# One quantization group of 16 tiles in place of two of 8, down weights quantized a whole output block at a time, and 32 weight slices quantized during attention

## The diff under test

The 22 inner tiles are grouped as 16, 4 and 2 and no longer as 8, 8, 4 and 2; for a group of 16 the transposes and the joining of maxima drop out, and the two small steps that are left work on 128 values. There are thus 24 units of down weights and not 32, and 48 units of hidden activations and not 64. The down weights of an output block are loaded and stored in one transfer each, to one of two buffers of 2,816 values a partition, which overlie the three buffers of slices and the sums of the layer norms. They begin once the last gate or up slice is stored, at the earliest in step 8 of the feed-forward part, and are all to be quantized before the first down stage. Attention quantizes 32 gate and up slices and not 26. The assumed costs get an entry for 16 tiles, and the list starts the feed-forward part as 8 us late and not 0.

```diff
--- before.py
+++ after.py
@@ -27,7 +27,7 @@
 SQ_BASE = 2.0 ** 22 * 83 / 64
 
 
-NGROUPS = ((0, 8, 0), (8, 8, 1024), (16, 4, 2048), (20, 2, 2560))
+NGROUPS = ((0, 16, 0), (16, 4, 2048), (20, 2, 2560))
 
 FFN = (("G", 2), ("G", 3), ("D", 2), ("G", 0), ("D", 3), ("G", 1), ("D", 0), ("D", 1))
 
@@ -151,7 +151,7 @@
 EARLY_FIRST = 5
 EARLY_PIECES = (3, 3, 3, 3, 3, 3, 3, 0)
 PIECE_US = (2.0, 1.5, 1.9, 1.3, 1.3, 1.3)
-N_BEFORE = 26
+N_BEFORE = 32
 
 
 def place_pieces(load):
@@ -236,6 +236,8 @@
         nt = NGROUPS[u[2]][1]
     elif u[0] == "w" and u[1] >= NG:
         nt = D_UNITS[u[1] - NG][2]
+    if nt == 16:
+        return 6.8 if u[0] == "w" else 8.0, 7.5
     return 1.9 + 0.38 * nt, 0.3 + 0.43 * nt
 
 
@@ -245,7 +247,7 @@
     for k in range(NPRE, NG):
         todo.append((max(k // 2 - 3, 0), 0, ("w", k)))
     for k in range(NG, len(WUNITS)):
-        todo.append((SEQ_AT["D", 2, 0] + D_UNITS[k - NG][0] - 3, 0, ("w", k)))
+        todo.append((SEQ_AT["D", 2, 0] + D_UNITS[k - NG][0] - 3, 8, ("w", k)))
     for kind, c in FFN:
         if kind == "G":
             for g, (t0, nt, _) in enumerate(NGROUPS):
@@ -257,7 +259,7 @@
         todo.append((SEQ_AT["G", 1, 0] - 3, SEQ_AT["G", 3, NHC - 1] + 3, ("x", 1, tq)))
     todo.sort(key=lambda x: x[0])
     work, order, done = {}, [], {}
-    late, tail = 0.0, None
+    late, tail = 8.0, None
     for i, s in enumerate(SEQ):
         room = 12.8 if s[0] == "G" else 17.2
         if O_STEP <= i < O_STEP + 8:
@@ -282,6 +284,8 @@
             tail = len(QU) + len(order) - 1 if free else None
         work[s] = here
     assert not todo and tail is None
+    assert all(done["w", k] < SEQ_AT["D", 2, 0] - 1 for k in range(NG, len(WUNITS)))
+    assert all(done["w", k] >= 8 for k in range(NG, len(WUNITS)))
     return order, work, done
 
 
@@ -291,6 +295,7 @@
 W_ORDER = [u[1] for u in QU if u[0] == "w"]
 assert W_ORDER == list(range(len(WUNITS)))
 W_V = {u: i + 1 for i, u in enumerate([v for v in QU if v[0] == "w"])}
+J16 = min(j for j, u in enumerate(QU) if u[0] == "h" or (u[0] == "w" and u[1] >= NG))
 X_V = {u: i + 1 for i, u in enumerate([v for v in QU if v[0] == "x"])}
 H_V = {u: i + 1 for i, u in enumerate([v for v in QU if v[0] == "h"])}
 
@@ -372,6 +377,8 @@
     W_t = [tile3(30720 + i * 1024, 8, 128) for i in range(3)]
     wv_t = tile3(33792, 8, DKV)
     U_t = [mem[:, 35840 + i * 1024:35840 + (i + 1) * 1024] for i in range(3)]
+    UD_t = [mem[:, o:o + DI] for o in (35840, 39936)]
+    sd_t = [mem[:, o:o + 1024].bitcast(BF16) for o in (38912, 42752)]
     sq_t = [mem[:, 38912 + i * 512:38912 + (i + 1) * 512].bitcast(BF16) for i in range(2)]
     acc1 = tile3(39936, 2, 512)
     acc2 = tile3(40960, 2, 512)
@@ -432,6 +439,8 @@
     u_in = [sem(f"u_in{i}") for i in range(3)]
     u_out = [sem(f"u_out{i}") for i in range(3)]
     ud_in = [sem(f"ud_in{i}") for i in range(3)]
+    dd_in = [sem(f"dd_in{i}") for i in range(2)]
+    dd_out = [sem(f"dd_out{i}") for i in range(2)]
     ud_out = [sem(f"ud_out{i}") for i in range(3)]
     xn_out = [sem(f"xn_out{i}") for i in range(2)]
     xn_in = [sem(f"xn_in{i}") for i in range(2)]
@@ -511,18 +520,18 @@
         return 8 if k < NG else D_UNITS[k - NG][2]
 
     def u_flat(k):
-        return U_t[k % 3][:, 0:u_size(k) * 128]
+        if k < NG:
+            return U_t[k % 3]
+        oc, t0, nt = D_UNITS[k - NG]
+        return UD_t[oc % 2][:, t0 * 128:(t0 + nt) * 128]
 
     def by_tile(flat, nt):
 
         return flat.rearrange("p (m i) -> p m i", i=nt)
 
     def u_dram(k, quantized):
-        if k < NG:
-            w, hc = GU_UNITS[k]
-            return ((wgq, wuq) if quantized else (wg_d, wu_d))[w][hc, :, :]
-        oc, t0, nt = D_UNITS[k - NG]
-        return (wdq if quantized else wd_d)[oc, :, t0 * 128:(t0 + nt) * 128]
+        w, hc = GU_UNITS[k]
+        return ((wgq, wuq) if quantized else (wg_d, wu_d))[w][hc, :, :]
 
     def own(k):
 
@@ -539,7 +548,7 @@
 
     def sq_view(j):
         nt = q_view(QU[j])[1]
-        flat = sq_t[j % 2][:, 0:nt * 128]
+        flat = (sq_t if j < J16 else sd_t)[j % 2][:, 0:nt * 128]
         return by_tile(flat, nt) if QU[j][0] == "w" else flat.rearrange("p (i m) -> p i m", m=128)
 
     def over(t, j):
@@ -624,9 +633,9 @@
                     if di == 0:
                         sp.wait_ge(pj_pe, len(PJ))
                         sp.wait_ge(nm_v, 4 * len(LN))
-                    if c == FFN[0][1]:
-                        for k in range(NG + 4 * oc, NG + 4 * oc + 4):
-                            sp.wait_ge(ud_out[k % 3], 16 * own(k))
+                    if di < 2:
+                        for i in range(2):
+                            sp.wait_ge(dd_out[i], 16 * 4)
                     if di >= 2:
                         sp.wait_ge(dn_pe, di - 1)
                     sp.dma_start(out=DW[di % 2], in_=wdq[oc, :, :]).then_inc(d_in[di % 2], 16)
@@ -698,13 +707,28 @@
                 gp.wait_ge(u_out[k % 3], 16 * own(k - 3))
             gp.dma_start(out=u_flat(k), in_=u_dram(k, False)).then_inc(ud_in[k % 3], 16)
 
-        for k in range(NPRE, NPRE + 3):
+        def load_down(oc):
+            if oc > 1:
+                gp.wait_ge(dd_out[oc % 2], 16 * (oc // 2))
+            gp.dma_start(out=UD_t[oc % 2], in_=wd_d[oc, :, :]).then_inc(dd_in[oc % 2], 16)
+
+        for k in range(NPRE, min(NPRE + 3, NG)):
             load_unit(k)
-        for k in range(NPRE, len(WUNITS)):
+        for k in range(NPRE, NG):
             gp.wait_ge(u_v, k + 1)
             gp.dma_start(out=u_dram(k, True), in_=u_flat(k)).then_inc(ud_out[k % 3], 16)
-            if k + 3 < len(WUNITS):
+            if k + 3 < NG:
                 load_unit(k + 3)
+        for k in range(NG - 3, NG):
+            gp.wait_ge((ud_out if k >= NPRE else u_out)[k % 3], 16 * own(k))
+        load_down(0)
+        gp.wait_ge(nm_v, 4 * len(LN))
+        load_down(1)
+        for oc in range(8):
+            gp.wait_ge(u_v, NG + 3 * oc + 3)
+            gp.dma_start(out=wdq[oc, :, :], in_=UD_t[oc % 2]).then_inc(dd_out[oc % 2], 16)
+            if oc < 6:
+                load_down(oc + 2)
 
 
     def pe_prog(pe):
@@ -1030,7 +1054,9 @@
         def squares(j):
             view, nt = q_view(QU[j])
             ac.wait_ge(qv_v, j + 1)
-            if j >= 2:
+            if j == J16:
+                ac.wait_ge(qn_v, j)
+            elif j >= 2:
                 ac.wait_ge(qn_v, j - 1)
             ac.activation(sq_view(j), view, AF.Square,
                           scale=SQ_SCALE).then_inc(qs_a, 1)
@@ -1160,8 +1186,11 @@
             view, nt = q_view(u)
             if u[0] == "w" and u[1] < NPRE:
                 ve.wait_ge(u_in[u[1] % 3], 16 * own(u[1]))
+            elif u[0] == "w" and u[1] < NG:
+                ve.wait_ge(ud_in[u[1] % 3], 16 * own(u[1]))
             elif u[0] == "w":
-                ve.wait_ge(ud_in[u[1] % 3], 16 * own(u[1]))
+                oc = D_UNITS[u[1] - NG][0]
+                ve.wait_ge(dd_in[oc % 2], 16 * (oc // 2 + 1))
             elif u[0] == "x" and u[1] < 2:
                 ve.wait_ge(xn_in[u[1]], 16)
             ve.drain()
@@ -1171,6 +1200,12 @@
         def scales(j):
             nt = q_view(QU[j])[1]
             pn = 16 // nt
+            if nt == 16:
+                ve.drain()
+                ve.tensor_scalar(bm[j % 2], m0, R6, 1e-12, ALU.mult, ALU.max)
+                ve.drain()
+                ve.reciprocal(rs, bm[j % 2])
+                return
             ve.drain()
             ve.transpose(m1, m0)
             ve.drain()
@@ -1184,11 +1219,12 @@
             u = QU[j]
             view, nt = q_view(u)
             pn = 16 // nt
-            ve.drain()
-            ve.transpose(rs.rearrange("p (b k) -> p b k", k=pn),
-                         rg[:, 0:128 // pn].unsqueeze(2).broadcast_to([128, 128 // pn, pn]))
-            ve.transpose(bm[j % 2].rearrange("p (b k) -> p b k", k=pn),
-                         mg[:, 0:128 // pn].unsqueeze(2).broadcast_to([128, 128 // pn, pn]))
+            if nt < 16:
+                ve.drain()
+                ve.transpose(rs.rearrange("p (b k) -> p b k", k=pn),
+                             rg[:, 0:128 // pn].unsqueeze(2).broadcast_to([128, 128 // pn, pn]))
+                ve.transpose(bm[j % 2].rearrange("p (b k) -> p b k", k=pn),
+                             mg[:, 0:128 // pn].unsqueeze(2).broadcast_to([128, 128 // pn, pn]))
             if u[0] == "x" and u[1] >= 2:
                 ve.wait_ge(pj_pe, max(PJ_NO["Q", u[1], 7], PJ_NO["V", u[1], 3]) + 1)
             ve.drain()
```

## The computation

```python
def fp4_quant_dequant(x):            # blocks of 16 along the last dim
    xb = x.reshape(shape[:-1] + (shape[-1] // 16, 16))
    scale = jnp.maximum(jnp.max(jnp.abs(xb), axis=-1, keepdims=True) / 6.0, 1e-12)
    idx = jnp.searchsorted(_MID, jnp.abs(xb / scale))
    return (_GRID[idx] * jnp.sign(xb / scale) * scale).reshape(shape)
...
def fp4_linear(x, w):
    return jnp.einsum('bsk,nk->bsn', fp4_quant_dequant(x), fp4_quant_dequant(w))
...
x = L0_attn_x                        # (8, 2048, 1024)
xn = _layernorm(x, axis=-1)
s = _L0_attn_ref(xn, ...)            # 16 query heads, 4 key/value heads, causal, layer norm, Wo
gate = fp4_linear(xn, w_gate)        # inner dimension 2816
y = fp4_linear(xn, w_up)
g = _silu(fp4_linear(jax.nn.silu(gate) * y, w_down))
return x + s * g
```

## The kernel as it stood

| | |
|---|---|
| time of three runs, median (range) | 3382.36 us (3376.51 to 3383.63) |
| profiled execution: time, span of slowest core | 3379.97 us, 3378.4 us |
| spans of the 8 cores | 3364.4 to 3378.4 us, granted clock 0.988 to 0.990 |
| TensorE (PE) busy / its weight loads (PEld) | 3231.1 us (96%) / 1857.8 us |
| VectorE (DVE), ScalarE (ACT), GpSimd (POOL) busy | 1896.7 us (56%), 882.6 us (26%), 146.1 us |
| 600 to 900 us, in attention: PE, DVE, ACT busy | 282.34, 196.42, 158.28 us of 300 |
| 1500 to 1600 us, start of the feed-forward part: PE, DVE busy | 92.54, 84.76 us of 100, clock 0.95 |
| 2400 to 3200 us: PE busy | all 800 us, DVE 43 to 86 us in each 200 us |
| DVE passes over 128x1024 float32 of one unit | maximum 1,539 ns on average, four further passes 1,225 ns each |
| its small steps at 8 tiles | 312, 286, 195, 553, 311 and 270 ns; the 553 ns is a reciprocal over 64 values, which takes 353 over 32 and 253 over 16 |
| weight loads of TensorE in the down steps | 313 ns median, 195 ns least (128x128) |

### Profiler output for the unedited kernel

One profiled execution on the slowest core, in us unless ns is written; L12 is line 12 of the kernel. 1 busy time (PEld: TensorE's weight loads), 2 busy tenths in 40 slices (PEclk: granted clock), 3 DMA queues, 4 the chain that ended last, 5 costly groups with the idle time before them and its releaser, 6 DMA issues.

```text
span 3378.4 us, 37075 instructions; the slowest of 8 cores (3364.4 to 3378.4 us)
## 1 busy us (share of the span) xinstructions
PE 3231.1 (96%) x12174; PEld 1857.8 (55%) x12174; DVE 1896.7 (56%) x2934; ACT 882.6 (26%) x1134; POOL 146.1 (4%) x289
## 2 busy tenths in 40 slices
PE   7899999999999999989999999999999999999999
PEld 3343333333333333357666666667777777777776
DVE  5665656666666666478879878982227200444000
ACT  1334534554456656421111111110001000000000
POOL 0010100000000000000000010000000000000000
PEclk9999999999999999999999999999999999999999
DMA  5311022101120011334443343333223322223332
GB/s 156 121 49 57 13 82 76 45 13 60 51 67 26 11 51 60 94 112 162 162 139 107 112 155 123 114 106 104 75 75 109 100 99 79 75 75 112 124 114 86
DMA packets 84635, 299.69 MB, mean 89 GB/s; under 512 B 10080, under 2 KB 10464, under 8 KB 79712
## 3 DMA queue, kind: packets, MB, share of 16 engines
q1 hardware_dynamic: 55456, 205.04, 18.1%
q10 hardware_dynamic: 17152, 50.34, 4.8%
q0 software_dynamic: 11840, 41.95, 3.6%
HBM read 241.71 MB, written 55.57 MB: 88 GB/s over the span
## 4 chain that ended last, share of the span: by engine, by line
PE 70%; DVE 13%; ACT 5%; DVEq 5%; issue 4%; DMA 3%; ACTq 1%; SPq 0%; POOLq 0%
PE ps L941 22%; PE ps L963 15%; PE ps L775 13%; PE ps L818 6%; PE ps L795 5%; PE ps L839 3%; DVE mem L1169 3%; ACT mem L1045 3%; PE ps L748 2%; DVE mem L1209 2%; DVE mem L1203 2%; DVEq L1202 2%; PE ps L764 1%; DVEq L1167 1%; DMA wdq<-mem 1%
## 5 line engine op out<-in xcount | busy, mean ns | idle before, releaser
L941 PE MATMUL ps<-mem 128*128 128x512 f32 x2816 | 1229.1, 599 | 33.7 <-DVE mem L1414 24.9
L941 PEld LDWEIGHTS ps<-mem 128*128 128x128 f32 x2816 | 881.8, 314 | 380.7 <-issue 63.1
L963 PE MATMUL ps<-mem 128*128 128x512 f32 x1408 | 608.1, 595 | 6.7 <-DMA mem<-wdq 6.7
L963 PEld LDWEIGHTS ps<-mem 128*128 128x128 f32 x1408 | 424.9, 302 | 189.1 <-issue 40.3
L775 PE MATMUL ps<-mem 128*128 128x512 f32 x1104 | 494.4, 599 | 1.8 <-DMA mem<-wq 0.7
L1317 DVE TENSOR_REDUCE mem<-mem 128x2 f32<-128x1024 bf16 (+2 forms) x320 | 336.6, 1056 | 231.4 <-ACT mem L1045 219.6
L1035 ACT ACTIVATE mem<-mem 128x1024 bf16<-128x1024 f32 (+2 forms) x156 | 139.2, 893 | 952.1 <-DVE mem L1195 952.1
L775 PEld LDWEIGHTS ps<-mem 128*128 128x128 f32 x1104 | 203.8, 190 | 266.0 <-issue 264.0
L1045 ACT ACTIVATE mem<-ps 128x1024 bf16<-128x1024 f32 (+2 forms) x320 | 287.1, 897 | 147.0 <-PE ps L748 129.6
L795 PE MATMUL ps<-mem 64*128 64x512 f32 (+3 forms) x1280 | 300.5, 546 | 15.4 <-DVE mem L1325 5.9
L1054 ACT ACTIVATE mem<-ps 128x1024 f32<-128x1024 f32 (+1 forms) x320 | 278.5, 898 | 78.2 <-PE ps L799 72.9
(11 more groups left out here) (87 smaller groups left out, 1700.8 us busy)
## 6 DMA issues: line engine op xcount, KB each, us to landing
mem<-wgq SPq DMA_DIRECT2D x88, 512.0 KB, 4.4
mem<-wuq SPq DMA_DIRECT2D x88, 512.0 KB, 5.5
mem<-wdq SPq DMA_DIRECT2D x32, 1408.0 KB, 6.6
mem<-wq ACTq DMA_DIRECT2D x32, 512.0 KB, 3.6
mem<-wo ACTq DMA_DIRECT2D x32, 512.0 KB, 3.6
s<-mem ACTq DMA_DIRECT2D x32, 256.0 KB, 4.0
mem<-wd POOLq DMA_DIRECT2D x16, 512.0 KB, 4.5
wdq<-mem POOLq DMA_DIRECT2D x16, 512.0 KB, 3.2
```

The costliest lines, as they stand in the source:

```text
L941: ins = pe.matmul(g_banks(gi)[:, w, :], by_tile(GW[gi % 2][:, w, :], 8)[:, :, i], XB[c % 2][:, i, :], start=(i == 0), stop=(i == 7))
L963: ins = pe.matmul(d_bank(di), w, hq[G_IX[c] % 2][:, i, :], start=(i == 0), stop=(i == NHC - 1))
```

## Expected

TensorE was taken to bound the kernel in both halves, busy 96% of the span. 3382 us less 40 regained in the feed-forward part plus 12 paid in attention gave 3354 us, range 3328 to 3384 us.

## Timing with the edit

New time over old: 0.9847, so faster.

The changed kernel takes 3325.8 us (median) against 3382.36 us; the ratio is 0.9847, 95% interval [0.9829, 0.9865], so it is 1.5% faster. The forecast was 3354 us with a range of 3328 to 3384 us. The median lies 2 us under the low end, and the time by the ratio (0.9847 x 3382.36 = 3331 us) just inside; the gain is 57 us by the medians and 52 us by the ratio, about twice the 28 us of the forecast. The ratios, and the times given for the experiments, leave out executions in which one die had a clearly lower granted clock and took longer for it.

The account below looks back on a forecast made before the run.

Parts of the forecast that it names:

- TensorE bounds the kernel; 51 us are lost between 1800 and 2400 us, and 40 of them come back: Feed-forward part: open waits and a granted clock of 0.96 to 0.97 lose TensorE 51 us; the change gives back 40.
- 104 us less work for VectorE in that stretch is what frees TensorE: Feed-forward part: moving six slices (54 us) and merging groups of eight (50 us) relieves VectorE, so TensorE waits less.
- One load wait of 10 us is left where 24.6 us stood: VectorE, feed-forward part: two whole-block buffers leave one load wait of about 10 us where large units had 24.6 us.
- The 6.7 us wait for a down weight goes because all down weights are stored before that stage: First down stage: storing all down weights before it removes TensorE's 6.7 us wait for a quantized down weight.
- The longer stride of the down weights stays hidden: Down stage: weight loads get a longer stride but, at 313 ns now, should stay hidden under 427 ns.
- Six more slices cost attention 10 to 15 us: Attention: 54 us more VectorE work, with VectorE about 64% busy, costs TensorE 10 to 15 us.

## Review

### Why the forecast had the right direction and half the size

**The main cause.** The list that places VectorE's quantizing work between the steps of the feed-forward part assumed less time than the work takes, waits for loads included. So steps in a row got more than the 13.7 us in which TensorE does one (eight of them took 137.6 us, 20.4 of it VectorE's waits for loads, where TensorE needs 109.3), the product of gate and up came late, and TensorE waited and then ran on for a while at half clock. With the costs of the list alone raised to a little above what the trace shows, and not one instruction of work removed, the kernel before took 3329.4 to 3332.7 us, ratio 0.9872 [0.9844, 0.9901]; with the start of the part also counted as 8 us late it took 3323.0 and 3326.4 us, where the changed kernel takes 3325.8.

The change reaches the same by other means: it makes the work fit the list. The down weights of an output block were listed at 26.6 us in units of 8, 8, 4 and 2 tiles; by the timeline they took 8.8 + 8.8 + 6.0 + 4.4 = 28 us, and 30.3 / 8 = 3.8 us of waits for loads. In units of 16, 4 and 2 they are listed at 14.3 + 5.4 + 3.8 = 23.6 us and take 13.2 + 6.0 + 4.4 = 23.6 us, with 3.1 / 8 = 0.4 us of waits. A list that was 5 us short for each output block is now right. (The raised costs of the experiment counted 34.9 us for the 28 + 3.8 = 31.8 us of the kernel before.)

**"TensorE bounds the kernel; 51 us are lost between 1800 and 2400 us, and 40 of them come back."** The bound was right and the size too small. All of the 51 us came back, and most of the rest of the gain came from the stretch from 1500 to 1600 us, which the sum had left out although the table before it shows TensorE at 92.5 of 100 us and a clock of 0.95 there: the wait for the last layer norm's statistics fell from 8.7 to 1.9 us, since the list now starts 8 us late and lets VectorE reach the norm sooner (in the kernel before with raised costs this start alone took the wait from 7.4 to 2.5 us). Waits gave back 38.5 us, and the clock behind them 19.6 us.

**"104 us less work for VectorE in that stretch is what frees TensorE."** This step failed. Between 1500 and 2400 us VectorE had 681 us of work before and 600 in the changed kernel, 82 less. With only the six slices moved out of the kernel before it had 635 us there, and the waits for the product stayed: 25.2 against 24.9 us, ratio 0.9969 [0.9956, 0.9982], 3363.7 to 3369.7 us. With the six slices moved back into the feed-forward part, the changed kernel had 635 us there too and kept its whole gain: ratio 0.9866 [0.9817, 0.9915], 3323.1 to 3325.6 us in three of four runs. And the kernel before with raised costs had 706 us there, more than before, and took 3329.4 to 3332.7 us. A share of busy time (83% to 85%) had been read as a queue that is too full; but what failed was a row of steps (eight of 16.0 to 18.7 us each), ahead of a stretch with room: in the kernel before VectorE was busy for only 94 of 200 us from 2200 to 2400 us. What had to change was where the work stands.

**"One load wait of 10 us is left where 24.6 us stood."** Right in kind: 3.1 us were left. As a reason for the gain it is one part: with the whole-block transfers but groups of 8 and no slices moved the kernel took 3344.4 and 3344.9 us, ratio 0.9911 [0.9882, 0.9940], some 20 us short of the full gain; the waits for the product had fallen to 6.9 us there. But the waits need not be removed: with the costs alone raised VectorE still waited 24.4 us for down weights, and TensorE neither for the product nor for a down weight.

**"The 6.7 us wait for a down weight goes because all down weights are stored before that stage."** It went, for another reason. In the kernel before the last of them was sent to be stored at 2096.9 us, and the wait was at 2268 us. SyncE's queue shows why (start, length, line):

```profile
2239.74 0.32 SPq L632 DMA_DIRECT2D mem<-wdq  x1
2264.11 0.34 SPq L606 DMA_DIRECT2D y<-mem  x1
2266.21 0.32 SPq L640 DMA_DIRECT2D mem<-s  x1
2266.58 0.42 SPq L641 DMA_DIRECT2D mem<-xT  x1
2267.31 0.32 SPq L632 DMA_DIRECT2D mem<-wdq  x1
```

The load of the next down weight stands in program order behind the store of an output block. VectorE formed that block late, behind a row of small hidden units (the same overfilling: 27.6 us between two outputs, where TensorE needs 44 x 0.427 = 18.8 us for one), so the store was issued at 2264.1 us and the load only at 2267.3. With the whole-block transfers and small units kept, 5.7 us of this wait stayed; with the costs raised it was gone, and so it was with only the six slices moved out.

**"The longer stride of the down weights stays hidden."** Right. It did not even make the weight loads longer: 296 ns in groups of 16 tiles, 313 ns in groups of 8.

**"Six more slices cost attention 10 to 15 us."** This failed: the first gate matmul came at 1442.2 us where it had come at 1441.9 (core 0), and the waits for score copies are 36.1 where they were 35.9 us. VectorE did 44 us more between 300 and 1400 us (747.9 against 704.1 us on core 0), and its idle time before the row maxima fell from 219.6 to 187.7 us: the pieces went into time in which VectorE waited for ScalarE's copies. That a wait of TensorE stands behind ScalarE, whose buffers VectorE frees, had been read as VectorE being late. With 38 slices in attention a first cost shows: waits on VectorE's product for the row maxima are 3 us longer.

**The sum.** Forecast: 40 back, 12 paid, 28 in all. Measured: 58 back and nothing paid. Both errors went the same way, and the second was a price taken from a busy share in place of a wait that would end later. That the direction came out right was in part luck: the reason given for it, less work for VectorE, is not what freed TensorE, and as far as the runs show the larger groups and transfers helped by fitting the list.

### What to carry to other kernels

When one engine fills the gaps of another by a fixed list of assumed costs, compare the list with the trace unit by unit, waits for loads and small sizes included, before taking any work away: here a few constants were worth as much as new groups, new buffers and moved work together. Add up the distances between the instructions that the bounding engine needs, over as many steps as it can run ahead and more (eight steps in 137.6 us where 109.3 were to be had), and do not go by the mean busy share of a stretch or by one long step. And when a load comes late, look at what stands before it in its own queue.

### What the runs showed of the hardware

**A wait costs twice.** In the three stretches of 200 us with waits, from 1800 to 2400 us of the kernel before, the granted clock was 0.96 to 0.97, with matmul records of up to 1217 ns where 592 is the rule: the lower of the two levels (1.2 in place of 2.4 GHz), behind a stretch in which TensorE stood idle. The 38.5 us of waits that went took 19.6 us of slower matmuls with them, half as much again. The Trainium skill, "TensorE: Matmul & The Clock Gate", part 1, says that the throttled state is the default and activity releases it. The trace agrees: in the changed kernel, where TensorE waits for nothing from 1600 to 2400 us, the clock is 1.00 there.

**A weight load has its time from the stride, up to a point.** Loads of 128x128 float32 weights take 190 ns when the columns are neighbours, and in the down steps 197 ns at a stride of 2 values, 308 at 4, 313 at 8 and 296 at 16 (medians 294 to 296). These are TensorE's weight loads in the last down step, for the groups of 16, of 4 and of 2 tiles in turn:

```profile
L987 PEld LDWEIGHTS ps<-mem x17: 291/296/300, 3300.1 to 3306.9; 128*128 128x128 f32 x17
```

```profile
L987 PEld LDWEIGHTS ps<-mem x8: 307/308/310, 3307.8 to 3310.8; 128*128 128x128 f32 x8
```

```profile
L987 PEld LDWEIGHTS ps<-mem x4: 197/197/197, 3311.2 to 3312.5; 128*128 128x128 f32 x4
```

The columns in the middle are minimum, median and maximum in ns. All of them stay under the 427 ns of a matmul record and cost nothing. The Trainium skill, "SBUF — State Buffer", section "Door 1: The DMA port swizzle", says that consecutive accesses within a 16-byte line run at full bandwidth, that two accesses in a line are enough for it, and that each access to a new line costs extra. The trace agrees: with a stride of 2 float32 values two of them share a line (197 ns), from a stride of 4 on each has a line of its own (308, 313 and 296 ns). The same section puts how far one can stride for free at 4 float32 values; here a stride of 4 was no longer free, 308 against 190 ns.

**Twice the elements cost less than twice the time.** A pass of VectorE over 128x2048 float32 takes 2,292 ns and one over 128x1024 takes 1,225 ns. With the transposes that dropped out, this took 1896.7 - 1818.1 = 78.6 us off VectorE's busy time. None of it was needed: the kernel before with raised costs and the late start reached 3323.0 and 3326.4 us with VectorE busy for 1898.2 us.
